# A graph layer with routed experts on one core: twelve pairs of tiles finished inside the main loop

### Which function is being tuned?

```python
# x (12500, 256) f32, 212500 edges sorted by destination
x = x + segment_sum(edge_weight[:, None] * (layernorm(x) @ gnn_W)[dst], src) + gnn_b
xn = layernorm(layernorm(x)) * gamma + beta
logits = xn @ Wr + br                       # 8 experts
top_vals, top_idx = top_k(logits, 2)
w = softmax(top_vals)
for e in range(8):                          # only for rows that chose e, by its weight w
    h = gelu(xn @ W1[e] + b1[e])            # 256 -> 512
    y += w_full[..., e, None] * (h @ W2[e] + b2[e])
out = x + y
```

### Which lines change?

Pairs 0 to 11 are taken back one per step, at the end of GpSimd's steps 37 to 48. VectorE finishes each in the following step (the last after step 48), and SyncE loads its residual and stores its output in the steps. They use buffers of their own: two pairs of expert rows, three pairs of residual and output. Pairs 12 to 48 are finished in the tail as before, with ring places counted from 12, and `finals_by` starts at 12 with the same slope. From step 37 on a step may hold five groups instead of four; by the formula steps 40 and 45 do, and 26 groups instead of 28 are left for the tail.

```diff
--- before.py
+++ after.py
@@ -129,14 +129,15 @@
     SLOTS = GROUPS * GT
     MAXT = max(2 * (b - a) for a, b in PARTS)
 
-    LATER, MOST = 2, 4
+    LATER, EARLY_TAKES = 2, 12
+    TAKES_AT = PAIRS - EARLY_TAKES
     starts = [b + LATER for _, b in PARTS[:-1]] + [PAIRS]
     STEP_GROUPS, g = [], 0
     for p in range(PAIRS):
         part = sum(p >= f for f in starts) - 1
         m = 0
         if part >= 0:
-            m = min(MOST, ceil_div(G0[part + 1] - g, starts[part + 1] - p))
+            m = min(4 if p < TAKES_AT else 5, ceil_div(G0[part + 1] - g, starts[part + 1] - p))
         STEP_GROUPS.append(list(range(g, g + m)))
         g += m
     TAIL_GROUPS = list(range(g, GROUPS))
@@ -224,12 +225,12 @@
         tok_ring = U[:, 0:RING * 2 * D].rearrange("p (r d) -> p r d", d=D)
         rec, row_word = carve(U[:, 0:RING * 2 * D], [((TILES * CPT, 2), i32), ((TILES * CPT,), i32)])
         y_ring = U[:, 2 * D:2 * D + YR * 4 * D].rearrange("p (r d) -> p r d", d=D)
-        (src_row, row_f, edge_w, gathered, onehot_w, xpair, norm, tokT, W1g, W2g, b2g, b1g, xs, xT, hT, ysb) = carve(
+        (src_row, row_f, edge_w, gathered, onehot_w, xpair, norm, tokT, W1g, W2g, b2g, b1g, xs, xT, hT, ysb, y_early, out_early) = carve(
             U[:, RING * 2 * D:ARENA], [
             ((TILES * CPT,), i32), ((TILES * CPT,), f32), ((TILES * CPT,), i32),
             ((2 * CPT, D), f32), ((2 * CPT, P), f32), ((4, D), f32), ((2, D), f32), ((2 * KD, P), f32),
             ((2 * KD, H), f32), ((2 * KH, D), f32), ((2, D), f32), ((2, KH), f32), ((4, D), f32), ((KD, GT), f32),
-            ((KH, GT), f32), ((4, D), f32)])
+            ((KH, GT), f32), ((4, D), f32), ((8, D), f32), ((6, D), f32)])
         out_ring = gathered[:, 0:2 * OR, :]
         assert OR <= CPT
         edge_wf = edge_w.bitcast(f32)
@@ -282,6 +283,8 @@
 
         s_fetched = [sem(f"s_fetched{r}") for r in range(YR)]
         s_fetch_ld, s_out_st = ([sem(f"{name}{r}") for r in range(OR)] for name in ("s_fetch_ld", "s_out_st"))
+        s_fetched_early = sem2("s_fetched_early")
+        s_early_ld, s_early_st = ([sem(f"{name}{r}") for r in range(3)] for name in ("s_early_ld", "s_early_st"))
         s_out = sem("s_out")
 
         def hold(engine, semaphore, value):
@@ -310,7 +313,7 @@
 
         def finals_by(n):
 
-            return min(max(0, min((3 * n - 1) // 2, TAKES_FIRST), (3 * n - 6) // 2), PARTS[-2][0])
+            return EARLY_TAKES + min(max(0, min((3 * n - 1) // 2, TAKES_FIRST), (3 * n - 6) // 2), PARTS[-2][0] - EARLY_TAKES)
 
         def halves(groups):
             k = ceil_div(len(groups), 2)
@@ -446,15 +449,15 @@
 
             def load_final(j):
 
-                r = j % OR
+                r, use = (j - EARLY_TAKES) % OR, (j - EARLY_TAKES) // OR
                 sp.wait_ge(s_res_st[j % 2], 16 * (j // 2 + 1))
-                if j >= OR:
-                    sp.wait_ge(s_out_st[r], 16 * (j // OR))
+                if use:
+                    sp.wait_ge(s_out_st[r], 16 * use)
                 sp.dma_start(out_ring[:, 2 * r:2 * r + 2, :], res_tiles[:, 2 * j:2 * j + 2, :]).then_inc(s_fetch_ld[r], 16)
 
             def store_final(j):
 
-                r = j % OR
+                r = (j - EARLY_TAKES) % OR
                 sp.wait_ge(s_out, j + 1)
                 if j == LAST_PAIR:
                     sp.dma_start(out[(TILES - 2) * P:(TILES - 1) * P, :], out_ring[:, 2 * r, :]).then_inc(s_out_st[r], 16)
@@ -462,10 +465,28 @@
                 else:
                     sp.dma_start(out_tiles[:, 2 * j:2 * j + 2, :], out_ring[:, 2 * r:2 * r + 2, :]).then_inc(s_out_st[r], 16)
 
+            def load_early(j):
+
+                r = j % 3
+                sp.wait_ge(s_res_st[j % 2], 16 * (j // 2 + 1))
+                if j >= 3:
+                    sp.wait_ge(s_early_st[r], 16 * (j // 3))
+                sp.dma_start(out_early[:, 2 * r:2 * r + 2, :], res_tiles[:, 2 * j:2 * j + 2, :]).then_inc(s_early_ld[r], 16)
+
+            def store_early(j):
+
+                r = j % 3
+                sp.wait_ge(s_out, j + 1)
+                sp.dma_start(out_tiles[:, 2 * j:2 * j + 2, :], out_early[:, 2 * r:2 * r + 2, :]).then_inc(s_early_st[r], 16)
+
             load_x(0)
             load_x(1)
             for p in range(PAIRS):
                 groups = STEP_GROUPS[p]
+                if p >= TAKES_AT + 2:
+                    store_early(p - TAKES_AT - 2)
+                if p >= TAKES_AT:
+                    load_early(p - TAKES_AT)
                 for g in groups[:2]:
                     load_up(g)
                     load_down(g)
@@ -479,16 +500,18 @@
             for g in TAIL_GROUPS[:2]:
                 load_up(g)
                 load_down(g)
+            store_early(EARLY_TAKES - 2)
             sp.wait_ge(s_agg, TILES)
-            for j in range(OR):
+            for j in range(EARLY_TAKES, EARLY_TAKES + OR):
                 load_final(j)
             store_residual(LAST_PAIR)
+            store_early(EARLY_TAKES - 1)
             STORED = 4
 
             def finish_pairs(a, b):
                 for j in range(a, b):
                     store_final(j)
-                    if OR <= j + OR - STORED < PAIRS:
+                    if EARLY_TAKES + OR <= j + OR - STORED < PAIRS:
                         load_final(j + OR - STORED)
             for n in range(TAILS):
                 finish_pairs(finals_by(n), finals_by(n + 1))
@@ -497,8 +520,10 @@
                     load_down(TAIL_GROUPS[n + 2])
             finish_pairs(finals_by(TAILS), PAIRS)
             for r in range(OR):
-                uses = ceil_div(PAIRS - r, OR)
-                sp.wait_ge(s_out_st[r], 16 * uses + (16 if LAST_PAIR % OR == r else 0))
+                uses = ceil_div(PAIRS - EARLY_TAKES - r, OR)
+                sp.wait_ge(s_out_st[r], 16 * uses + (16 if (LAST_PAIR - EARLY_TAKES) % OR == r else 0))
+            for r in range(3):
+                sp.wait_ge(s_early_st[r], 16 * ceil_div(EARLY_TAKES - r, 3))
 
 
         @block.gpsimd
@@ -593,6 +618,30 @@
                                 out_offset=bass.IndirectOffsetOnAxis(ap=slot[0:n, 2 * j + t, k:k + 1], axis=0),
                                 in_=tok_ring[0:n, ring(j) + t, :], in_offset=None,
                                 compute_op=ALU.bypass).then_inc(s_sent[part], 16)
+
+            def take(j):
+
+                if j < EARLY_TAKES:
+                    ring_, r, landed = y_early, j % 2, s_fetched_early[j % 2]
+                    if j >= 2:
+                        pool.wait_ge(s_out, j - 1)
+                else:
+                    r = (j - EARLY_TAKES) % YR
+                    ring_, landed = y_ring, s_fetched[r]
+                    if j >= EARLY_TAKES + YR:
+                        pool.wait_ge(s_out, j - YR + 1)
+                for t in range(2):
+                    n = LAST if j == LAST_PAIR and t == 1 else P
+                    for k in range(2):
+                        q.indirect_dma_start(
+                            out=ring_[0:n, 4 * r + 2 * t + k, :], out_offset=None, in_=expert_out[0:G0[part_of(j) + 1] * GT, :],
+                            in_offset=bass.IndirectOffsetOnAxis(ap=slot[0:n, 2 * j + t, k:k + 1], axis=0),
+                            compute_op=ALU.bypass).then_inc(landed, 16)
+
+            def answered(groups):
+
+                for h in range(2):
+                    pool.wait_ge(s_y_st[h], 16 * ((groups + 1 - h) // 2))
 
             pool.wait_ge(s_split, 1)
             for p in range(PAIRS):
@@ -607,34 +656,20 @@
                 for i in ended:
                     a, b = PARTS[i]
                     send_pairs(i, range((a + b) // 2, b))
-
-            def take(j):
-
-                r = j % YR
-                if j >= YR:
-                    pool.wait_ge(s_out, j - YR + 1)
-                for t in range(2):
-                    n = LAST if j == LAST_PAIR and t == 1 else P
-                    for k in range(2):
-                        q.indirect_dma_start(
-                            out=y_ring[0:n, 4 * r + 2 * t + k, :], out_offset=None, in_=expert_out[0:G0[part_of(j) + 1] * GT, :],
-                            in_offset=bass.IndirectOffsetOnAxis(ap=slot[0:n, 2 * j + t, k:k + 1], axis=0),
-                            compute_op=ALU.bypass).then_inc(s_fetched[r], 16)
-
-            def answered(groups):
-
-                for h in range(2):
-                    pool.wait_ge(s_y_st[h], 16 * ((groups + 1 - h) // 2))
+                if p >= TAKES_AT:
+                    if p - TAKES_AT in [a for a, _ in PARTS]:
+                        answered(G0[part_of(p - TAKES_AT) + 1])
+                    take(p - TAKES_AT)
 
             for part in range(2, len(PARTS) - 1):
                 pool.wait_ge(s_sent[part], 64 * PART_PAIRS[part])
             last = len(PARTS) - 1
-            for j in range(TAKES_FIRST):
+            for j in range(EARLY_TAKES, EARLY_TAKES + TAKES_FIRST):
                 if j in [a for a, _ in PARTS]:
```

(21 more changed lines are left out.)

### Where does the old version spend its time?

One profiled execution on the slowest core, in us unless ns is written; L12 is line 12 of the kernel. 1 busy time (PEld: TensorE's weight loads), 2 busy tenths in 40 slices (PEclk: granted clock), 3 DMA queues, 4 the chain that ended last, 5 costly groups with the idle time before them and its releaser, 6 DMA issues.

```text
span 3490.8 us, 44013 instructions
## 1 busy us (share of the span) xinstructions
PE 2604.0 (75%) x13818; PEld 2240.2 (64%) x13818; DVE 1719.1 (49%) x4378; ACT 644.2 (18%) x1608; POOL 2339.8 (67%) x2396
## 2 busy tenths in 40 slices
PE   4888872544458787398885888859885998998785
PEld 3777771433346676287774777648774887877664
DVE  9999994333323435234452444524443345353344
ACT  1444420000011111021121111212111121122111
POOL 1333336777777777777777777777777777776555
PEclk8999985767678888699997999879997999999998
DMA  3555613333365655466654666547764776778988
GB/s 100 180 175 173 196 36 91 116 116 116 111 189 178 188 179 158 142 216 204 197 172 148 213 206 214 157 153 225 221 195 153 220 247 199 230 232 261 318 276 264
DMA packets 447747, 642.71 MB, mean 184 GB/s; under 512 B 71356, under 2 KB 343827, under 8 KB 447555
## 3 DMA queue, kind: packets, MB, share of 16 engines
q0 software_dynamic: 112288, 299.43, 28.6%
q1 hardware_dynamic: 280629, 287.82, 26.0%
q10 hardware_dynamic: 54638, 53.18, 4.5%
HBM read 489.49 MB, written 150.71 MB: 183 GB/s over the span
## 4 chain that ended last, share of the span: by engine, by line
POOL 57%; issue 25%; DVE 10%; PE 4%; DMA 3%; SPq 1%; ACT 0%; DVEq 0%; POOLq 0%; ACTq 0%
POOL U L579 51%; POOL expert_in L591 5%; PE ps L1418 3%; DVE U L784 2%; DMA U<-in_b_cols 2%; DVE U L776 1%; DVE U L1044 1%; PE ps L1405 1%; DVE small L727 1%; DVE U L687 1%; DVE U L746 1%; DVE U L782 0%; DVE U L751 0%; POOL U L619 0%; DVE U L763 0%
## 5 line engine op out<-in xcount | busy, mean ns | idle before, releaser
L579 POOL DMA_INDIRECT U<-features,U x1862 | 1798.3, 966 | 573.6 <-issue 566.9
L1363 PE MATMUL ps<-U 128*128 128x256 f32 x3724 | 965.2, 424 | 622.6 <-DMA U<-features,U 622.6
L1363 PEld LDWEIGHTS ps<-U 128*128 128x128 f32 x3724 | 797.5, 216 | 777.7 <-DMA U<-features,U 595.1
L1418 PE MATMUL ps<-U 128*128 128x256 f32 x2464 | 575.5, 387 | 12.2 <-ACT U L1204 12.2
L1405 PE MATMUL ps<-U 128*128 128x256 f32 x2464 | 560.0, 380 | 6.1 <-DVE U L940 5.9
L1418 PEld LDWEIGHTS ps<-U 128*128 128x128 f32 x2464 | 465.3, 194 | 80.9 <-ACT U L1204 18.3
L1405 PEld LDWEIGHTS ps<-U 128*128 128x128 f32 x2464 | 466.2, 190 | 77.0 <-DVE U L940 11.5
L887 DVE TENSOR_SCALAR U<-iota_row,U 128x128 f32<-128x128 f32 x1862 | 487.6, 368 | 14.4 <-PE ps L1363 13.0
L1204 ACT ACTIVATE U<-ps,U 128x256 f32<-128x256 f32 x616 | 258.4, 471 | 1196.6 <-PE ps L1405 1196.6
L940 DVE COPY U<-ps 128x512 f32<-128x512 f32 x154 | 106.5, 692 | 724.9 <-PE ps L1252 724.6
L533 POOL DMA_INDIRECT edge_lists<-listed,list_at x128 | 160.6, 1255 | 380.0 <-issue 219.6
(11 more groups left out here) (161 smaller groups left out, 1814.8 us busy)
## 6 DMA issues: line engine op xcount, KB each, us to landing
U<-in_W SPq DMA_DIRECT2D x230, 512.0 KB, 4.2
expert_in<-zeros SPq DMA_DIRECT2D x77, 512.0 KB, 6.4
U<-expert_in SPq DMA_DIRECT2D x154, 256.0 KB
expert_out<-U ACTq DMA_DIRECT2D x154, 256.0 KB, 4.7
U<-features,U POOLq DMA_INDIRECT x1862
U<-in_b SPq DMA_DIRECT2D x115, 128.0 KB, 4.9
residual<-U SPq DMA_DIRECT2D x49, 256.0 KB, 5.0
U<-residual SPq DMA_DIRECT2D x49, 256.0 KB, 6.6
```

The source lines that it names most:

```text
L579: q.indirect_dma_start(out=gathered[:, s * CPT + c, :], out_offset=None, in_=features[:, :], in_offset=bass.IndirectOffsetOnAxis(ap=src_ro ...
L1363: last = mm(ps[:, AGG + s, 0:D], onehot_w[:, s * CPT + c, :], gathered[:, s * CPT + c, :], start=(c == 0), stop=(c == CPT - 1))
L1418: last = mm(ps[:, YB, j * D:(j + 1) * D], hT[:, k, j * P:(j + 1) * P], W2g[:, KH * h + k, :], start=(k == 0), stop=(k == KH - 1))
```

### What were the times without the change?

| | |
|---|---|
| median of 3 runs | 3494.19 us (3493.97 to 3501.36) |
| profiled execution, its time | 3492.59 us |
| its span | 3490.8 us |
| mean granted TensorE clock | 0.87 |
| TensorE matmuls | 2604.0 us busy, 75% |
| GpSimd | 2339.8 us busy, 67% |
| VectorE | 1719.1 us busy, 49% |
| ScalarE | 644.2 us busy, 18% |
| chain that ended last | GpSimd 57%, issue 25%, VectorE 10%, TensorE 4%, DMA 3% |
| moved by DMA | 642.71 MB, 184 GB/s |

### What happened to the run time?

| | median | lowest to highest |
|---|---|---|
| before | 3497.78 us | 3493.97 to 3501.98 |
| the change | 3529.75 us | 3528.72 to 3530.43 |

A forecast was written before the change was run, and what follows sets the result against it. The prediction took GpSimd's queue of indirect transfers to set the pace in steps 37 to 48. Its terms, 55 - 21 - 7 - 6 = +21 us, gave 3515 us as likeliest, range 3496 to 3532 us.

The forecast's parts named there:

- 28 us less in the tail: Tail: two groups fewer give 21 us; three groups after finishing stops go at 8.2 instead of 10.4 us, 7 more.
- 6 us less at the end: Behind the last group: 6 pairs remain instead of 10, so the last takes can follow sooner, by some 6 us.
- The gather term: Steps 37 to 48: takes added to GpSimd's queue, 5 us a pair, bring the last tile sum 55 us later.
- The rival, a tail limited by its bytes: Tail: 12 pairs and two groups give back 52 us, about 3490 us; chance faster 0.11, within 0.2% 0.13.
- The two groups run in TensorE's slack: Steps 37 to 48: the two groups moved there fit TensorE's slack, which the slower steps widen; no size given.

### Why was the prediction right, and which of its terms were off?

The forecast was +21 us, from 55 us of added queue time, 28 us less in the tail and 6 us less at the end. The result was 32 us slower. The direction and the mechanism, GpSimd's queue, were right; each of the three terms erred by some us, all to the same side (4, 5 and 1.5 us, together the 11 us that are missing), and 3529.75 us lies 2 us under the upper end of the range, 3532; 3.6 us of the distance from the forecast 3515 are the higher median of the kernel before in these runs.

**Main cause: the takes stand in the queue that paces the steps.** In steps 37 to 48 GpSimd issues one indirect transfer after another, at 1.25 us each, and nothing else holds it up. Forty-four more ahead of the last gather, 43.0 us busy and 13.4 us of issue, moved that gather 59.1 us back, apart from 4.8 us of drift between the two executions. With as many bytes fetched from other rows by SyncE's plain copies, and four groups a step in both kernels, the last gather moved -0.3 instead of 57.1 us, and the time was 0.9988 instead of 1.0125 times that of before: 48 us of price are this queue. It is less than the 57 us mainly because TensorE, with more time beside the later gathers, has less left to do behind the last one: the last addition of the steps' groups comes 33.8 us after it, with the copies 39.5. In the Trainium skill, the page "DMA: Bandwidth & Descriptors", section "Issuing engines are not separate DMA queues", says that issuing on another engine saves only the time in which the sequencer initiates the transfer, and that this is usually small beside the transfer. The first half agrees with these runs: what SyncE's copies save is GpSimd's time. By the second half that time is usually small. Here a take of 128 KB holds GpSimd for 1.25 us; that is short beside its 5.7 us (median in the tail) from issue to landing, but three times the 0.43 us that 128 KB are at the tail's 302 GB/s, and in a queue of one transfer after another the 1.25 us count in full.

**The gather term was 4 us short.** It had 5 us a pair; measured are 59.1 / 11 = 5.4 us. The takes took 977 ns on average in these steps, with the 0.30 us of issue 5.1 us a pair; the other 0.3 us a step lie in the gathers beside them (969 ns on average, 963 in the same steps before), for a reason that stays open.

**The tail gave back 22.7 instead of 28 us.** The forecast counted two groups at 10.4 us, and three groups that go at 8.2 instead of 10.4 because finishing has run out. Measured from the last addition of the steps' groups, the 28 groups before took 284.8 us: 10.17 each and not 10.4, for the last three already followed at 8.13 us. The change's 26 took 259.5 us, the last four at 8.13 us and the 22 ahead of them at 10.3. So two groups fewer gave 20.3 us and the faster last groups 5, not 7; and 2.7 us were lost again, since the steps' last group was added 38.3 us after the last gather instead of 35.6. The end gave 4.5 of the 6 us. The forecast took a product that ends at 3456 us for that of the last group; it was the last but one, the last addition starts at 3464.3, so the wait behind it that could go was 8 us shorter than it looked.

**The rival, a tail limited by its bytes, fell.** It said that 12 pairs of 1.05 MB are worth 42 us there. With the twelve pairs not finished at all, four groups a step, and nothing paid, the kernel was only 11 us faster than before (0.9968, 0.9958 to 0.9979). Finishing goes on at 1.5 pairs a group until it has run out. In that kernel the last seven intervals between additions were 8.1 us, in the kernel before the last three, and the intervals ahead of them averaged 10.5 and 10.4 us. So taking pairs away does not speed a group that still has finishing beside it; it frees the last groups, which then go at TensorE's 8.13 us, and shortens the end. What paces a group with finishing beside it was not tried. Its bytes may still do it: 1.6 MB and 1.5 pairs of 1.05 MB are 10.5 us at 302 GB/s, an estimate from the tail's own rate. The trace shows a chain that may do it as well: late in the changed kernel's tail the intervals alternate, 8.1 us and 12 to 15, and there 22.4 us for two groups are a second product (4.9), two pairs' additions (4.1), SyncE's store, residual load and the issue of the next group's loads behind them (4.8), the landing of those (7.4) and TensorE's transposes (1.1). SyncE issues a group's weights only after it has waited for the additions of the pairs that it stores first.

**"The two groups run in TensorE's slack" was right only beside the takes.** With the takes in, five groups a step instead of four moved the last gather 2 us (59.1 against 57.1) and made the kernel about 12 us faster (ratios 1.0091 and 1.0125, uncertain by 9 us). Without the takes there is no such slack: five groups alone moved the last gather 8.9 us, as GpSimd waited 6.3 us for TensorE to release a buffer and 4.2 us for VectorE's routing, and left 13 instead of 10 pairs for the end, which grew from 26.5 to 41.7 us; the kernel was 10 us slower. So part of the queue's 59 us hid work of TensorE. With pairs 0 to 11 not finished at all and five groups a step, the last gather still moved 10.1 us, and the early pairs' price there is 47 us (ratios 1.0091 and 0.9958).

The price taken apart, by ratios, in the order in which these kernels add one thing to another: the pairs leave the tail, -11 us (uncertain by 4); their traffic and additions in the loop, +7 (5); their transfers in GpSimd's queue, +48 (7); two groups moved from the tail under the wider steps, -12 (9). That these add up to the +32 is no check, since each kernel starts from the one before it; in another order the parts would differ, as the two groups show.

### What carries over to other kernels?

Before work is moved into a stage, look at which engine paces it and what of the moved work that engine itself has to issue: bytes that are cheap for the DMA engines can be dear for the queue that starts them. Work that leaves a stage gives back only what its pacing lets through: here a loop dealt it out at 1.5 pairs a group, and 12 pairs fewer of 49 gave 11 us. A rate that is changed together with the work was not tried. And measure two parts of a change both alone and together: five groups a step cost 10 us alone, in the steps and at the end, and gave 12 beside the takes.

### What did the runs show of the hardware that was not expected?

- The pitch of indirect transfers hardly depended on the traffic: in the changed kernel the gathers of steps 38 to 48 took 969 ns on average, and the takes of the tail, where the DMA engines were 0.82 to 0.99 busy, 960 ns, both with 0.30 us of issue before the next. The 44 takes in the steps took 977 ns on average in the changed kernel and 951 with four groups a step.
- Executions of one kernel drift by some microseconds in parts that are the same: the gather that opens step 37 started between 2494.0 and 2501.1 us in the profiles of eight kernels that do the same work up to there, and the kernel before took 3493.0 to 3504.2 us over 16 runs on one chip and 3486.0 to 3498.7 over 19 on another. Effects under 5 us can't be read from two spans; they were read from ratios over several runs and from starts counted from step 37 on.
